# Another order of loads, statistics, low parts and splits in the attention stage, and of sums and comparisons in MLP and FFN

**Trace summary.** One profiled execution on the slowest core, in us unless ns is written; L12 is line 12 of the kernel. 1 busy time (PEld: TensorE's weight loads), 2 busy tenths in 40 slices (PEclk: granted clock), 3 DMA queues, 4 the chain that ended last, 5 costly groups with the idle time before them and its releaser, 6 DMA issues. The chain is left out here.

```text
span 2582.2 us, 33022 instructions
## 1 busy us (share of the span) xinstructions
PE 2503.0 (97%) x12164; PEld 2068.5 (80%) x12164; DVE 1774.7 (69%) x2540; ACT 738.3 (29%) x1073; POOL 983.2 (38%) x946
## 2 busy tenths in 40 slices
PE   6899999999999999999999999999999999999999
PEld 5777787888888878888887888888788788878887
DVE  7666677777777775655656556776877786776667
ACT  4333333333333231221212113222222322232222
POOL 2455566566665113424234243232222322222223
PEclk9999999999999999999999999999999999999999
DMA  5566667878878459588687796775586569545654
GB/s 177 190 216 212 218 217 230 232 224 233 233 220 241 147 207 330 202 302 285 238 300 235 259 299 221 278 246 188 221 306 211 201 227 302 195 173 223 240 191 138
DMA packets 353727, 594.31 MB, mean 230 GB/s; under 512 B 140480, under 2 KB 236864, under 8 KB 339776
## 3 DMA queue, kind: packets, MB, share of 16 engines
q1 hardware_dynamic: 330560, 559.13, 64.7%
q10 hardware_dynamic: 23040, 33.56, 3.8%
HBM read 447.89 MB, written 144.70 MB: 229 GB/s over the span
## 5 line engine op out<-in xcount | busy, mean ns | idle before, releaser
L449 PE MATMUL ps<-XCh,WU 128*128 128x512 f32 x1512 | 589.7, 390 | 8.6 <-DVE U L1447 5.4
L450 PE MATMUL ps<-XCl,WU 128*128 128x512 f32 x1512 | 588.3, 389 | 0.0
L451 PE MATMUL ps<-XCh,WU 128*128 128x512 f32 x1512 | 588.3, 389 | 0.0
L825 POOL TENSOR_TENSOR hh<-C 128x512 f32<-128x512 f32 x108 | 152.4, 1411 | 804.0 <-ACT C L1049 804.0
L816 POOL TENSOR_TENSOR UTl<-hh,UTh 128x512 fp32r<-128x512 f32 x216 | 295.3, 1388 | 337.5 <-ACT UTh L1012 337.5
L449 PE MATMUL ps<-WD,UTh 128*128 128x512 f32 x864 | 338.2, 391 | 11.7 <-DVE res L1383 9.8
L449 PEld LDWEIGHTS ps<-XCh,WU 128*128 128x128 f32 x1512 | 283.8, 188 | 72.7 <-DVE U L1447 7.1
L451 PE MATMUL ps<-WD,UTl 128*128 128x512 f32 x864 | 337.5, 391 | 0.0
L450 PE MATMUL ps<-WD,UTh 128*128 128x512 f32 x864 | 337.4, 390 | 0.0
L451 PEld LDWEIGHTS ps<-XCh,WU 128*128 128x128 f32 x1512 | 283.8, 188 | 59.0
L450 PEld LDWEIGHTS ps<-XCl,WU 128*128 128x128 f32 x1512 | 283.8, 188 | 58.4
(11 more groups left out here) (148 smaller groups left out, 3873.3 us busy)
## 6 DMA issues: line engine op xcount, KB each, us to landing
WU<-wu_dram SPq DMA_DIRECT2D x108, 1792.0 KB, 7.3
WD<-wd_dram SPq DMA_DIRECT2D x216, 512.0 KB, 5.5
qk_dram<-rs ACTq DMA_DIRECT2D x32, 512.0 KB, 2.6
sums<-qk_dram ACTq DMA_DIRECT2D x128, 128.0 KB, 3.8
on_dram<-sc SPq DMA_DIRECT2D x31, 512.0 KB, 3.5
sums<-on_dram SPq DMA_DIRECT2D x124, 128.0 KB, 3.1
xT_dram<-stage SPq DMA_DIRECT2D x56, 256.0 KB, 4.9
stage<-xT_dram SPq DMA_DIRECT2D x56, 256.0 KB, 8.9
```

The lines of the kernel that those rows point to most:

```text
L449: pe.matmul(dst, lh, rh, start=start, stop=False, skip_group_check=True)
L450: pe.matmul(dst, lh, rl, start=False, stop=False, skip_group_check=True)
L451: return pe.matmul(dst, ll, rh, start=False, stop=stop, skip_group_check=True)
L825: pool.tensor_tensor(hh[:, s % 2, u, 1], C21[:], C22[:], ALU.mult).then_inc(hh2_ok, 1)
```

**Timings so far.**

| | before |
|---|---|
| median of 3 runs (lowest to highest) | 2590.01 us (2587.17 to 2591.03) |
| profiled execution: its own time / its span | 2584.74 us / 2582.2 us |
| TensorE (PE) busy in the span | 2503.0 us, 97% |
| VectorE (DVE) busy | 1774.7 us, 69% |
| ScalarE (ACT) busy | 738.3 us, 29% |
| GpSimd (POOL) busy | 983.2 us, 38% |
| PE busy in 30 to 60 us / 60 to 90 us, granted clock | 24.77 us, 0.83 / 21.50 us, 0.83 |
| PE busy in 200 to 300 us / 400 to 600 us, granted clock | 94.02 us, 0.98 / 197.22 us, 1.00 |

**Task.**

```python
def _L0_attn_ref(hidden_states, attn_norm_w, q_w, k_w, v_w, g_w, o_w, gnorm_w, mlp_norm_w, gate_w, down_w):
    residual = hidden_states                       # 4 x 1024 x 512
    h = rmsnorm(hidden_states, attn_norm_w)
    q = (h @ q_w).reshape(B, T, N_HEADS, DK)       # 8 heads of 64
    k = (h @ k_w).reshape(B, T, N_HEADS, DK)
    v = (h @ v_w).reshape(B, T, N_HEADS, DV)       # 8 heads of 128
    g = (h @ g_w).reshape(B, T, N_HEADS, DV)
    q, k = (rope(q), rope(k))
    q = q * DK ** (-0.5)
    o = chunk_retention(q, k, v)
    o = rmsnorm(o, gnorm_w) * (g * jax.nn.sigmoid(g))
    h = o.reshape(B, T, N_HEADS * DV) @ o_w
    residual = h + residual
    h = rmsnorm(residual, mlp_norm_w)
    y = h @ gate_w                                 # 512 x 2816
    gate, y = jnp.split(y, 2, axis=-1)
    h = gate * jax.nn.sigmoid(gate) * y @ down_w   # 1408 x 512
    return residual + h

def _L0_ffn_ref(x, w_gate, w_up, w_down):          # hidden width 2048
    h = jax.nn.silu(x @ w_gate) * (x @ w_up)
    h_sparse = _sparsify_2to4(h)                   # the 2 of 4 with the largest magnitude stay
    return h_sparse @ w_down

x = x + _L0_attn_ref(_layernorm(x), ...)
x = x + _L0_ffn_ref(_layernorm(x), ...)
```

**Change tried.** In the attention stage: SyncE's queue now takes the row tile of step t+2, the store of step t-2 and the load of the turned heads ahead of the raw weights; the four pieces of o_w are loaded after the turned rows of step 1 (they were loaded at the start) and split in step 1 (they were split in step 0 and behind it). VectorE takes the row statistics of tile t+2 at the end of step t (they were taken at the start of step t+1), and subtracts the low parts of the turned heads behind the transposes of q and k (they were done ahead of the rotary embedding). ScalarE rounds the heads' high parts behind the scaling and rounding of the raw weights (they were ahead of them). In MLP, the first pair of row sums is made in the middle of unit 9 (it was made at the end of unit 8). In FFN, the first down-projection sums of a macro's border are added ahead of all low parts of the new operands (they came after the first), and in a macro's first unit the comparisons of four magnitudes are made in two portions.

```diff
@@ -482,7 +483,7 @@
             sp.dma_start(norms[:, 2 * KC:2 * KC + 1], gnorm_w.rearrange("(p k) -> p k", k=1), allow_slow_non_contiguous=True).then_inc(tab_in, 16)
             sp.wait_ge(x1_ok, 1)
             sp.dma_start(xt[:], x_rows[row_tile(1)]).then_inc(x_in, 16)
-            load_pieces(sp, 4, NP1)
+            load_pieces(sp, 4, KEPT)
 
             def load_x(t):
                 sp.wait_ge(x1_ok, t)
@@ -625,17 +626,19 @@
                     store_up(job, 0, 1)
                 if t + 1 < STEPS:
                     land_h(t + 1)
+                if t + 2 < STEPS:
+                    load_x(t + 2)
+                if t > 1:
+                    store_x2(t - 2)
+                if t:
+                    land_on(t - 1)
+                else:
+                    load_pieces(sp, KEPT, NP1)
                 if t + 1 == JOB_STEP:
                     sp.wait_ge(w_lo, NP1)
                     load_raw(0)
                 if job is not None and job + 1 < JOBS:
                     load_raw(job + 1)
-                if t:
-                    land_on(t - 1)
-                if t + 2 < STEPS:
-                    load_x(t + 2)
-                if t > 1:
-                    store_x2(t - 2)
                 if t == STEPS - 2:
                     sp.wait_ge(x2_out, 16 * (STEPS - 3))
                     load_last_xn()
@@ -920,14 +923,16 @@
                 act.copy(made_h[2], raw[:, 0:2].rearrange("p c n -> p (c n)")).then_inc(job_hi, 1)
 
             def step(t, first, last):
-                if t > 1:
-                    on_round(t - 2)
                 job = job_of(t)
                 if job is not None:
                     if job < JOBS2:
                         scale_raw(job)
                     job_round(job, 0)
                     job_round(job, 1)
+                if t > 1:
+                    on_round(t - 2)
+                if t == 1:
+                    split_pieces(act, KEPT, NP1, True)
                 if first:
                     split_pieces(act, 8, 11, True)
                 act.wait_ge(v_ps, t + 1)
@@ -939,8 +944,6 @@
                     land_qk(t)
                 act.wait_ge(g_ps, 2 * t + 1)
                 act.activation(gates(0), ps[:, 4].rearrange("p (r a e) -> p r a e", a=2, e=DV), ACT.Silu).then_inc(sg_ok, 1)
-                if first:
-                    split_pieces(act, 12, 14, True)
                 if not first:
                     land_qk(t)
                 act.wait_ge(g_ps, 2 * t + 2)
@@ -953,8 +956,6 @@
                     hT_round(t + 1)
                 else:
                     on_round(t - 1)
-                if first:
-                    split_pieces(act, 14, NP1, True)
                 squares = rs[:].rearrange("p (a h) e -> p a (h e)", a=2)
                 act.wait_ge(o_ps, t + 1)
                 act.activation(squares[:, 1], ps[:, 3], ACT.Square, scale=DV ** -0.5).then_inc(osq_ok, 1)
@@ -1256,13 +1257,6 @@
 
             def step(t, c, b, first=False, last=False, update=True):
                 later = lambda n: not isinstance(t, int) or t >= n
-                if not last:
-                    stats(t + 1)
-                    dve.wait_ge(stat, t + 2)
-                if later(2):
-                    onT_rest(2 * t - 2)
-                if not last:
-                    aggregate()
                 if last:
                     xn_stats(BSUB - 1, BSUB)
 
@@ -1273,6 +1267,8 @@
                 hd = DK // 2
                 if later(3):
                     dve.wait_ge(x2_out, 16 * (t - 2))
+                if not first:
+                    dve.wait_ge(oss_ok, t)
                 dve.tensor_tensor(rc[:], qkp, cos.broadcast_to([P, 2 * H, DK]), ALU.mult).then_inc(rope_prod, 1)
                 dve.tensor_tensor(rs[:, :, 0:hd], qkp[:, :, hd:DK],
                                   sin[:, :, 0:hd].broadcast_to([P, 2 * H, hd]), ALU.mult).then_inc(rope_prod, 1)
@@ -1293,6 +1289,8 @@
                     dve.transpose(rs_flat[:, 512 * a:512 * a + 512], qk_flat[:, 512 * a:512 * a + 512]).then_inc(qk_turn, 1)
                 if first:
                     split_pieces(dve, 8, 12, False)
+                if later(2):
+                    onT_rest(2 * t - 2)
                 dve.wait_ge(qk_turn, 2 * t + 2)
                 if not first:
                     turn_heads(t - 1)
@@ -1301,6 +1299,8 @@
                     if later(3):
                         dve.wait_ge(x2_ok, t - 2)
                     make_x1(t + 1, (b + 1) % B)
+                if isinstance(t, int) and t == 1:
+                    split_pieces(dve, KEPT, NP1, False)
                 if isinstance(t, int) and t == STEPS - 2:
                     xn_stats(0, BSUB - 1)
                 if last:
@@ -1318,8 +1318,6 @@
                                   ALU.mult).then_inc(s_ok, 1)
                 if not last:
                     hT_rest(t + 1)
-                if first:
-                    split_pieces(dve, 12, 14, False)
                 if update:
                     update_state(t, b)
                 if last:
@@ -1332,9 +1330,15 @@
                         dve.wait_ge(osq_ok, 2 * t + 1)
                     dve.tensor_tensor(sc[:, PAIRS * a:PAIRS * a + PAIRS], ps[:, 2 + a].rearrange("p (h e) -> p h e", e=DV),
                                       sg[:, PAIRS * a:PAIRS * a + PAIRS], ALU.mult).then_inc(og_ok, 1)
+                ahead = not isinstance(t, int) or t + 2 < STEPS
+                if ahead:
+                    stats(t + 2)
+                    dve.wait_ge(stat, t + 3)
                 dve.wait_ge(osq_ok, 2 * t + 2)
                 dve.tensor_reduce(oss[:], rs[:].rearrange("p a d -> p (a d)").rearrange("p (h e) -> p h e", e=DV),
                                   AX_X, ALU.add).then_inc(oss_ok, 1)
+                if ahead:
+                    aggregate()
                 dve.wait_ge(og_ok, 2 * t + 2)
 
             dve.memset(state[:], 0.0).then_inc(state_ok, 1)
@@ -1347,9 +1351,11 @@
             hT_rest(0)
             split_pieces(dve, 1, 8, False)
             dve.wait_ge(state_ok, 1)
+            stats(1)
+            dve.wait_ge(stat, 2)
+            aggregate()
             dve.wait_ge(tab_in, 48)
             step(0, 0, 0, first=True)
-            split_pieces(dve, 14, NP1, False)
             for b in range(1, B):
                 step(b, 0, b)
             with dve.Fori(1, CH - 1) as c:
@@ -1385,10 +1391,16 @@
             def compare(q):
                 need(dve, kept, 4 * q)
                 dve.wait_ge(ab_ok, q + 1)
-                for m in range(1, 4):
-                    first = 1 + m * (m - 1) // 2
-                    dve.tensor_tensor(cmp[:, first:first + m], ab[:, 0:m], ab[:, m:m + 1].broadcast_to([P, m, TOK]),
-                                      ALU.is_ge).then_inc(cmp_ok, 1)
+                for m in (1, 2):
+                    compare_with(m)
+
+            def compare_with(m):
+                first = 1 + m * (m - 1) // 2
+                dve.tensor_tensor(cmp[:, first:first + m], ab[:, 0:m], ab[:, m:m + 1].broadcast_to([P, m, TOK]),
+                                  ALU.is_ge).then_inc(cmp_ok, 1)
+
+            def compare_rest(q):
+                compare_with(3)
                 dve.wait_ge(cmp_ok, 3 * q + 2)
                 dve.tensor_tensor(cmp[:, 0], cmp[:, 1], cmp[:, 2], ALU.add).then_inc(win_ok, 1)
                 dve.wait_ge(win_ok, 4 * q + 1)
@@ -1417,11 +1429,15 @@
                     q = 2 * (s - 1 - SEL0) + u // 2
                     if u % 2 == 0:
                         compare(q)
+                        if u or place_in_macro(s):
+                            compare_rest(q)
                     else:
                         count_wins(q)
                         zero_losers(q, s - 1, u // 2, (0, 1))
 
             def select_late(s, u):
+                if s - 1 >= SEL0 and u == 0 and place_in_macro(s) == 0:
+                    compare_rest(2 * (s - 1 - SEL0))
                 if s - 1 >= SEL0 and u % 2:
                     zero_losers(2 * (s - 1 - SEL0) + u // 2, s - 1, u // 2, (3, 2))
 
@@ -1453,6 +1469,8 @@
                 need(dve, hh2_ok, n)
                 dve.tensor_tensor(C22[:], ps[:, UD], U4[:], ALU.add).then_inc(sum_ok, 1)
                 select_early(s, u)
+                if macro < 4 and f == SUMS_UNITS[1]:
+                    row_sums(macro + 1, 0)
                 dve.wait_ge(prod_ps, 7 * n + 6)
                 dve.tensor_tensor(C12[:], ps[:, UB], U4[:], ALU.add).then_inc(sum_ok, 1)
                 hidden1(n)
@@ -1464,10 +1482,10 @@
                         half_stats(macro + 1, STAT_UNITS.index(f))
                     if f in TURN_UNITS:
                         turn(macro + 1, TURN_UNITS.index(f))
-                    if f in SUMS_UNITS:
+                    if f in SUMS_UNITS and (macro >= 4 or f == SUMS_UNITS[1]):
                         row_sums(macro + 1, SUMS_UNITS.index(f))
                 if n + 1 in MACRO_FIRST and n + 1 < UNITS:
-                    first = 4 if macro < 4 else 1
```

(1 more changed line is left out.)

**Forecast.** TensorE was taken to bound the kernel, busy for 97% of the span. Terms of 15 + 7 + 2 + 4 + 2 = 30 us, taken as 24 us, gave 2566 us, between 2556 and 2582 us in 8 of 10 cases.

**Outcome.** The edit saved 1.2% of the run time.

| | before | after |
|---|---|---|
| median of four runs each, same chip | 2588.59 us | 2558.88 us (2553.24 to 2561.63) |
| after / before | | 0.9883, 95% interval 0.9866 to 0.9900 |
| profiled execution: own time / span | 2584.74 us / 2582.2 us | 2561.53 us / 2559.5 us |
| TensorE busy | 2503.0 us | 2493.5 us |
| granted clock, 30 to 60 us / 60 to 90 us | 0.83 / 0.83 | 0.91 / 0.94 |

A forecast was written before the change was run, and what follows sets the result against it.

The forecast's parts named there:

- TensorE bounds the kernel: Whole kernel: TensorE is busy for 97% of the span, so at most its 79 us of idle time can be gained.
- The clock's term: Whole kernel: fewer long pauses bring back 2 us of reduced clock.
- The rotary embedding would no longer start late: Attention, VectorE: tile wait, statistics and heads' low parts leave the front of the embedding, some 2.4 us per step.
- 15 us over the steady steps: Attention's steady steps: 15 us gained, as the scores usually wait 1.0 to 1.3 us per step for q's turned copy.
- what the heads' low parts now delay stays inside the time gained: Attention: the rows of the next step, now delayed by the heads' low parts, cost nothing beyond the time gained.
- 7 us in steps 0 and 1: Attention's start: 7 us gained, as o_w's loads and splits no longer stand in front of the turned tiles.
- 4 us in MLP: MLP: 4 us gained, as the load has landed one unit later; VectorE waited up to 8.6 us for turned operands.
- 2 us at FFN's borders: FFN's borders: 2 us gained; TensorE's waits for its down additions were 9.8 us.
- The slower rival: Attention: raw weights land 2 us later, q and k go later, about 0.5 us in 27 steps, 2604 us; slower: 0.04.
- 6 us were taken off the sum for uncovered waits: Whole kernel: each freed wait uncovers the next one, so the sum of 30 us was taken as 24 us.

**Why the prediction was right in its time and wrong in its parts.**

The forecast was 2566 us with a range of 2556 to 2582 us, the measured time 2558.88 us. Two of the changed parts make most of the gain of 29.7 us. First, the order of SyncE's queue: put alone into the kernel before, with row tile, store and heads ahead of the raw weights, it took 2576.13 us against 2590.11 us, 0.9959 (0.9937 to 0.9982). Second, the order in MLP and FFN: with it alone undone in the changed kernel, the time rose from 2558.88 to 2569.05 us, and nine pauses of TensorE that add up to 12.9 us came back at the same places. The third part is o_w's later load and split, 5 us by the times and 8 us by the traces when it was undone. Moving the heads' rounding and low parts later costs 6 to 10 us. By the traces, up to the first unit of MLP, these parts give 11.1 us (queue) + 8.0 us (o_w, up to step 2; 4.6 us up to the first unit) - 10.1 us (heads' parts) = 5.6 to 9.0 us, where the change gains 8.6 us. By the medians they fall short: 14.0 + 5.0 - 9.6 = 9.4 us, where the changed kernel with the old order in MLP and FFN is 20.9 us under the kernel before (2569.05 against 2589.96 us). The runs assign the other 11 us to no part; single runs of the kernel before are up to 16 us apart.

- **TensorE bounds the kernel, so the gain is in its pauses, with 2 us more from the clock.** Right in its first half: TensorE's idle time in the span fell from 79.2 to 66.0 us. The clock's term was too small: the same 12,164 matmuls took 2503.0 us before and 2493.5 us after, 9.5 us less, and the granted clock over the span rose from 0.992 to 0.997.
- **The rotary embedding would no longer start late.** Right: in the changed kernel it waits for TensorE in 29 steps, 47.1 us between 100 and 900 us (3.2 us in 4 steps before), so q and k are what it waits for. But this start was worth less than was thought: with the heads' rounding and low parts put back in front of it, it waits only 7.5 us for TensorE, and the kernel is 10 us faster. And the cause was put too broadly. The prediction gave the gain to the statistics, the heads' parts and the wait for the row tile together. The wait for the tile, 47.3 us before, ended with the queue's order alone. The statistics moved alone made the kernel 18 us slower (2608.04 us), since they then waited 79.8 us for the tile.
- **15 us over the steady steps.** This is the step that failed. From step 2 to 28 the trace shows 726.0 us after against 729.6 us before; two more kernels with the same order in these steps (one with the old order in MLP and FFN, one with o_w's loads and splits put back) took 720.4 and 723.6 us, so the gain is some 4 to 9 us. In these steps the scores' waits did fall, from 22.6 to 13.1 us, but TensorE's wait for the next rows' low parts rose from 0.8 to 9.9 us, and its idle time stayed (23.9 us before, 23.6 us after). The assurance that what the heads' low parts now delay stays inside the time gained did not hold: with them and ScalarE's rounding put back, the kernel took 2549.28 us, 10 us less. The queue's order alone took 715.7 us over these steps, less than the full change.
- **7 us in steps 0 and 1.** About right: 10.1 us up to step 2, 5.9 us of them idle time and 4.2 us busy time, with the granted clock from 30 to 60 us at 0.91 instead of 0.83 and from 60 to 90 us at 0.94 instead of 0.83. With o_w's loads and splits put back, 8.0 us of the 10.1 us were gone.
- **4 us in MLP.** About right: 5.8 us between the first units of MLP and FFN; the three pauses of 1.04, 2.28 and 1.04 us behind the row sums went away.
- **2 us at FFN's borders.** Under-sized: 8.3 us. The 9.8 us of waits for the down additions were five pauses, two of them in the last unit, out of the change's reach; three of 2.37 to 2.38 us stood at FFN's macro borders, where the low parts of the first operand (2.30 us on VectorE) ran ahead of the addition that TensorE waited for. With three of 0.48 us in the units behind, 8.6 us were to be had. Reading where the five pauses stood would have given this number.
- **Not foreseen: a loss behind the last steps.** From step 28 to the first unit the change lost 5.1 us (110.1 against 105.0 us), 2.7 us of it in one pause in which TensorE waits for the heads' low parts. The queue's order alone shows the same stretch at 109.1 us and the same pause, and the two kernels with the old queue took 105.0 and 105.7 us, so the loss comes with the queue's order.
- **The slower rival** (raw weights land late, q and k are sent late, 2604 us) did not occur. The raw weights' place did matter, but with the opposite sign: with them ahead again in the changed kernel it took 2580.82 us, as GpSimd's low parts of the raw weights then ran together with VectorE's work on the heads and the rows.

So the total was near partly by luck: an over-sized term of the steady steps (15 for 4 to 9 us) was offset by under-sized ones in FFN (2 for 8.3 us) and of the clock (2 for 9.5 us, which is spread over the stages' figures), and 6 us were taken off the sum for uncovered waits.

What stays open, beside the 11 us above, is what the statistics add when they stand together with the queue's order. No kernel had just these two. The steps 2 to 28 took 715.7 us with the queue's order alone and 718.6 us with the changed kernel's statistics and queue but the heads' parts in their old place, so the traces show no gain from them there.

**What to carry to other kernels.**

In a queue that works in order, put the small transfers that the critical engine waits for ahead of the large ones that only fill later work: that alone gave 11 to 14 us here. Moving a consumer earlier without moving its load turned the same wait into a longer one (18 us slower). After a reorder, look at what now ends each wait of the bounding engine, as here over the whole span one wait fell by 14.7 us and another rose by 8.0 us; and split a wait's total into its single pauses before sizing a term.

**What the runs showed of the hardware.**

Some of VectorE's and GpSimd's instructions lengthen each other when they overlap, and the moment when GpSimd's work becomes ready is set by a DMA's place in a queue. The scaling of the heads (two operands in SBUF, 128 x 1024) took 2.57 us beside GpSimd's subtractions of the raw weights' low parts. In the eight traces it took 1.21 to 1.24 us in each of the 207 executions that none of these subtractions overlapped, among them 49 beside GpSimd's product of k and its decay (128 x 512), and 2.06 to 2.57 us in 38 of the 41 that one overlapped. Two subtractions of 512 columns each took 4.49 us together beside it, and 3.42 us in the changed kernel, where they came after it. The blocked time lies inside the recorded duration and not in the idle time before it. With the raw weights ahead again, the steps with FFN jobs took 467.3 us, 22 to 28 us more than the changed kernel (445.8 us) and two others with its order in these steps (439.8 and 441.2 us).

The Trainium skill, "SBUF — State Buffer", section "Who interferes with whom", states that a VectorE instruction with two SBUF inputs contends with a GpSimd instruction that reads SBUF, and that the port pair which the two engines share is an exclusive lock. The trace agrees: the scaling that began at 653.02 us, 0.51 us into a subtraction, took 2.57 us, its own 1.22 us and 1.35 us more.
